# Banded attention: one query/key projection with partner rows exchanged by DMA, and a probability copy between two pairs of exponentials

## The diff under test

The exchanged copies of the query and key weights and biases are gone; the weights that a group loads for queries and keys shrink from 8 to 4 blocks of 128 columns. A unit is now two pairs of heads by 512 tokens, and each group has four (queries, then keys, of each half of the tokens). ScalarE lifts a unit from PSUM to SBUF and adds the bias; four DMAs on the SyncE queue write it to a second tile with each head's two 32-row halves exchanged; GpSimd multiplies that by sine and adds the cosine product, which VectorE now takes from the lifted tile. There are two buffers of each tile. The units move to other steps of the pipeline (steps 3, 4, 7 and 0 of eight, values at 1 and 2), and the head starts one step earlier. On ScalarE, the copy of the previous block's turned probabilities moves from ahead of the four exponentials to between the first two and the last two.

```diff
 @block.sync
...
-                    sp.wait_ge(projected, ONE + b * NU + g * 8)
-                    sp.dma_start(w_qk[:], weights[:, 0:8 * P]).then_inc(qk_loaded, 16)
+                    sp.wait_ge(projected, ONE + b * NU + g * 4)
+                    sp.dma_start(w_qk[:], weights[:, 0:4 * P]).then_inc(qk_loaded, 16)
                     sp.wait_ge(v_projected, ONE + b * 2 * G + 2 * g)
...
+                    for u in range(4 * g, 4 * g + 4):
+                        sp.wait_ge(lifted, ONE + b * NU + u + 1)
+                        for half in range(4):
+                            to, of = half * 32, (half ^ 1) * 32
+                            sp.dma_start(qk[to:to + 32, u % 2, :, :], lifted_qk[of:of + 32, u % 2, :, :]).then_inc(swapped[u % 2], 16)
 @block.gpsimd
                 def add_rotation(u):
+                    _, c, _ = unit(u)
+                    pool.wait_ge(swapped[u % 2], ONE + (b * (NU // 2) + u // 2 + 1) * 64)
+                    nc.gpsimd.tensor_tensor(qk[:, u % 2, :, :], qk[:, u % 2, :, :],
+                                            sin[:, None, tokens(c)].to_broadcast([P, 2, CH]), ALU.mult).then_inc(turned, 1)
+                    pool.wait_ge(turned, ONE + b * NU + u + 1)
                     pool.wait_ge(rotated, ONE + b * NU + u + 1)
...
-                    nc.gpsimd.tensor_tensor(qk[:, u % NQK, :], rope[:, u % 2, 0, :], rope[:, u % 2, 1, :], ALU.add).then_inc(qk_ready, 1)
+                    nc.gpsimd.tensor_tensor(qk[:, u % 2, :, :], qk[:, u % 2, :, :], rope[:, u % 2, :, :], ALU.add).then_inc(qk_ready, 1)
...
-                for u in range(0, NU, 4):
-                    for stage, at in ((add_rotation, u), (add_rotation, u + 1), (split_queries, u), (split_queries, u + 1),
-                                      (add_rotation, u + 2), (add_rotation, u + 3)):
-                        stage(at)
-                    if u % 8:
-                        scatter.step(pool, b * G + u // 8)
+                for u in range(0, NU, 2):
+                    add_rotation(u)
+                    add_rotation(u + 1)
+                    split_queries(u)
+                    if u % 4:
+                        scatter.step(pool, b * G + u // 4)
 @block.tensor
                 def project(u):
...
-                    for half in range(2):
-                        at = ((kind * 2 + pair) * 2 + half) * P
-                        ins = nc.tensor.matmul(banks[:, half, :], w_qk[:, at:at + P], xnb[:, tokens(c)], start=True, stop=True)
+                    for pair in range(2):
+                        at = (kind * 2 + pair) * P
+                        ins = nc.tensor.matmul(banks[:, pair, :], w_qk[:, at:at + P], xnb[:, tokens(c)], start=True, stop=True)
 @block.vector
                 def rotate(u):
...
-                    for half, table in ((0, cos), (1, sin)):
-                        at = g % G * NB0 + (kind * 2 + pair) * 2 + half
-                        ins = nc.vector.scalar_tensor_tensor(rope[:, u % 2, half, :], banks[:, half, :], biases[:, at:at + 1],
-                                                             table[:, tokens(c)], ALU.add, ALU.mult)
-                    ins.then_inc(rotated, 1)
+                    nc.vector.tensor_tensor(rope[:, u % 2, :, :], lifted_qk[:, u % 2, :, :], cos[:, None, tokens(c)].to_broadcast([P, 2, CH]),
+                                            ALU.mult).then_inc(rotated, 1)
...
-                    for what, u in units_at(s - 2, last):
+                    for what, u in units_at(s - 3, last):
                         if what == "qk" and unit(u)[2]:
                             split_keys(u)
...
-                    for what, u in units_at(s, last):
+                    for what, u in units_at(s - 1, last):
                         if what == "qk":
                             rotate(u)
 @block.scalar
+                def lift(u):
+                    g, _, kind = unit(u)
+                    act.wait_ge(projected, ONE + b * NU + u + 1)
+                    act.wait_ge(swapped[u % 2], ONE + (b * (NU // 2) + u // 2) * 64)
+                    act.wait_ge(rotated, ONE + b * NU + max(u - 1, 0))
+                    act.wait_ge(k_lo_ready if u % 2 else q_lo_ready, ONE + b * NU // 2 + u // 2)
+                    for pair in range(2):
+                        at = g % G * NB0 + kind * 2 + pair
+                        ins = nc.scalar.activation(lifted_qk[:, u % 2, pair, :], pair_of(("qk", u), last)[:, pair, :], ACT.Identity,
+                                                   bias=biases[:, at:at + 1])
+                    ins.then_inc(lifted, 1)
...
-                    for stage, m in ((keep_scale, s - 3), (keep_turned, s - 1)):
-                        if is_block(m, last):
-                            stage(m)
-                    for what, u in units_at(s - 1, last):
+                    if is_block(s - 3, last):
+                        keep_scale(s - 3)
+                    if is_block(s, last):
+                        exponentiate(s, 0)
+                    if is_block(s - 1, last):
+                        keep_turned(s - 1)
+                    if is_block(s, last):
+                        exponentiate(s, 1)
+                    for what, u in units_at(s, last):
+                        (lift if what == "qk" else keep_values)(u)
+                    for what, u in units_at(s - 2, last):
                         if what == "qk":
                             keep_high(u)
-                    if is_block(s, last):
-                        exponentiate(s)
-                    for what, u in units_at(s, last):
-                        if what == "v":
-                            keep_values(u)
```

More of the change, by code:

```diff
@@ L29 @@
 CH = 512
-QKV = 8 * P + GH * HD
-NB0 = 10
+QKV = 4 * P + GH * HD
+NB0 = 6
 HI, LO = 24, 25
@@ L184, in _ @@
                 for k in range(2 * G):
-                    at = k // 2 * NB0 + 8 + k % 2
+                    at = k // 2 * NB0 + 4 + k % 2
                     ins = nc.tensor.matmul(ps[:, 3, 0:D], biases[:, at:at + 1].to_broadcast([P, P]), wo[:, k, :],
@@ L220, in banded_attention @@
     xnb = sb("a0_xnb", [P, S])
-    w_qk, w_v = sb("a0_w_qk", [P, 8 * P]), sb("a0_w_v", [P, GH * HD])
+    w_qk, w_v = sb("a0_w_qk", [P, 4 * P]), sb("a0_w_v", [P, GH * HD])
     rope = sb("a0_rope", [P, 2, 2, CH])
-    NQK = 4
-    qk = sb("a0_qk", [P, NQK, CH])
+    qk, lifted_qk = sb("a0_qk", [P, 2, 2, CH]), sb("a0_lifted_qk", [P, 2, 2, CH])
     q_hi, q_lo = sb("a0_q_hi", [P, 2, S], F32R), sb("a0_q_lo", [P, 2, S], F32R)
@@ L236, in banded_attention @@
     projected, rotated, qk_ready = sem("a0_projected"), sem("a0_rotated"), sem("a0_qk_ready")
+    lifted, turned = sem("a0_lifted"), sem("a0_turned")
+    swapped = [sem(f"a0_swapped{j}") for j in range(2)]
     hi_ready, q_lo_ready, k_lo_ready = sem("a0_hi_ready"), sem("a0_q_lo_ready"), sem("a0_k_lo_ready")
@@ L244, in banded_attention @@
     NB = G * TB
-    NU = G * 8
-    HEAD, LOOP, TAIL = range(-4, TB), range(TB, NB + TB), range(TB, NB + 4)
+    NU = G * 4
+    HEAD, LOOP, TAIL = range(-5, TB), range(TB, NB + TB), range(TB, NB + 4)
     def unit(u):
-        return u // 8, u // 4 % 2, u // 2 % 2, u % 2
-    def split_before(u):
-        return u // 4 * 2 + u % 2
+        return u // 4, u // 2 % 2, u % 2
     def is_block(m, last):
@@ L259, in units_at @@
     def units_at(s, last):
-        first, r = {4: 0, 5: 2, 0: 4, 1: 6}, s % 8
-        g = (s + 4) // 8 if r >= 4 else s // 8
+        kind, g, n = {3: ("qk", (s + 5) // 8, 0), 4: ("qk", (s + 5) // 8, 1), 7: ("qk", (s + 5) // 8, 2), 0: ("qk", s // 8, 3),
+                      1: ("v", s // 8, 0), 2: ("v", s // 8, 1)}.get(s % 8, ("", -1, 0))
         if g < 0 or last and g >= G:
             return []
[L265 to L270, removed]
+        return [(kind, g * (4 if kind == "qk" else 2) + n)]
+    uses = [[use for s in range(-5, stop) for use in ([("score", s)] if is_block(s, last) else []) + units_at(s, last)]
             for last, stop in ((False, LOOP.stop), (True, TAIL.stop))]
@@ L300, in _ @@
                     weights = qkv_dram[:, g, :]
-                    sp.wait_ge(projected, ONE + b * NU + g * 8)
-                    sp.dma_start(w_qk[:], weights[:, 0:8 * P]).then_inc(qk_loaded, 16)
+                    sp.wait_ge(projected, ONE + b * NU + g * 4)
+                    sp.dma_start(w_qk[:], weights[:, 0:4 * P]).then_inc(qk_loaded, 16)
                     sp.wait_ge(v_projected, ONE + b * 2 * G + 2 * g)
-                    sp.dma_start(w_v[:], weights[:, 8 * P:]).then_inc(v_loaded, 16)
+                    sp.dma_start(w_v[:], weights[:, 4 * P:]).then_inc(v_loaded, 16)
+                    for u in range(4 * g, 4 * g + 4):
[3 more added lines that the diff above has]
+                            sp.dma_start(qk[to:to + 32, u % 2, :, :], lifted_qk[of:of + 32, u % 2, :, :]).then_inc(swapped[u % 2], 16)
         @block.gpsimd
@@ L309, in add_rotation @@
                 def add_rotation(u):
```

(57 more changed lines are left out.)

## The program it belongs to

```python
def _apply_rope(x):
    ...
    x1, x2 = jnp.split(x, 2, axis=-1)
    rot = jnp.concatenate([-x2, x1], axis=-1)
    return x * cos + rot * sin
...
q = _apply_rope(proj(Wq, bq))
k = _apply_rope(proj(Wk, bk))
v = proj(Wv, bv)
...
scores = jnp.einsum('bhnqd,bhnkd->bhnqk', qb, kcat) * scale
...
scores = jnp.where(valid[None, None], scores, jnp.asarray(-1e+30, scores.dtype))
attn = jax.nn.softmax(scores, axis=-1)
ctx = jnp.einsum('bhnqk,bhnkd->bhnqd', attn, vcat)
merged = ctx.reshape(b, NH, s, HD).transpose(0, 2, 1, 3).reshape(b, s, NH * HD)
return merged @ Wo.T + bo
```

## The kernel as it stood

| | |
|---|---|
| Time before, median of 3 runs | 2430.23 us (2429.1 to 2432.05) |
| Time of the profiled execution | 2432.61 us |
| Span of the profiled execution | 2430.9 us |
| Mean granted TensorE clock | 0.921 |
| TensorE matmul busy (PE) | 2026.0 us, 83% |
| VectorE busy (DVE) | 1524.4 us, 63% |
| ScalarE busy (ACT) | 1312.6 us, 54% |
| GpSimd busy (POOL) | 578.8 us, 24% |
| Projection of queries and keys (L357) on PE | 255.8 us busy, records from 80.3 to 867.9 us |

### Profiler output for the unedited kernel

How to read it: one execution, slowest core, us unless ns; L and a number is a source line. 1 busy time by engine, 2 the same in 40 slices (tenths; PEclk the granted TensorE clock), 3 DMA queues, 4 the chain that set the end, 5 groups by cost and what they waited for, 6 DMA issues and landing times. The chain is left out here.

```text
span 2430.9 us, 44702 instructions
## 1 busy us (share of the span) xinstructions
PE 2026.0 (83%) x12912; PEld 1200.7 (49%) x12913; DVE 1524.4 (63%) x3338; ACT 1312.6 (54%) x3127; POOL 578.8 (24%) x624
## 2 busy tenths in 40 slices
PE   4599989998999979999324899999999999995991
PEld 4367666666666766666222333343343334332770
DVE  5577767776777762222353987877777787760331
ACT  1255545555555555555201376777677677774440
POOL 0334334343343411111465003000300210000115
PEclk6799999999999999999656699999999999998996
DMA  8000001000000011111210000000000000001112
GB/s 267 27 17 17 17 18 31 18 16 18 16 30 19 17 37 40 39 39 39 71 43 8 1 1 10 1 2 2 10 1 2 1 10 1 1 1 72 42 45 75
DMA packets 53803, 67.99 MB, mean 28 GB/s; under 512 B 9313, under 2 KB 42977, under 8 KB 52962
## 3 DMA queue, kind: packets, MB, share of 16 engines
q1 hardware_dynamic: 43618, 45.03, 5.8%
q0 software_dynamic: 9984, 20.47, 2.8%
HBM read 41.35 MB, written 24.12 MB: 27 GB/s over the span
## 5 line engine op out<-in xcount | busy, mean ns | idle before, releaser
L1252 DVE TENSOR_REDUCE a_halfmax<-ps 128x2 f32<-128x1024 f32 x512 | 601.4, 1219 | 133.9 <-PE ps L1139 132.1
L1362 ACT ACTIVATE a_probT<-ps 128x512 f32<-128x512 f32 x1024 | 544.4, 602 | 248.2 <-PE ps L1192 247.3
L1192 PE MATMUL ps<-a_qm,a_padded 64*128 64x512 f32 x1024 | 362.5, 445 | 28.6 <-ACT a_padded L1315 18.0
L1192 PEld LDWEIGHTS ps<-a_qm,a_padded 64*128 64x128 f32 x1024 | 160.1, 186 | 328.8 <-ACT a_probT L1362 276.0
L1139 PE MATMUL ps<-a_padded,a_qs 64*128 64x512 f32 x1024 | 284.3, 475 | 44.4 <-DVE a_halfmax L1252 24.5
L357 PE MATMUL ps<-a_xnb,a_w_qk 128*128 128x512 f32 x512 | 255.8, 625 | 36.0 <-DMA a_w_qk<-in_qkv 19.8
L1202 PE MATMUL ps<-a_probT,a_vaug 128*32 128x512 f32 x2048 | 275.0, 609 | 0.7 <-ACT a_probT L1362 0.7
L535 ACT ACTIVATE a_prob<-a_masked,a_negmax 128x256 f32<-128x256 f32 (+1 forms) x512 | 247.1, 485 | 14.6 <-DVE a_negmax L467 14.6
L316 POOL TENSOR_TENSOR a_qk<-a_rope 128x512 f32<-128x512 f32 x128 | 163.3, 1288 | 359.5 <-DVE a_rope L450 358.6
L805 POOL DMA_DIRECT2D rows_out<-e_y x120 | 64.7, 539 | 654.1 <-DVE e_y L890 314.9
L544 ACT COPY a_probT<-ps 128x512 f32<-128x512 f32 x112 | 65.6, 586 | 253.3 <-PE ps L390 253.3
(11 more groups left out here) (186 smaller groups left out, 3316.3 us busy)
## 6 DMA issues: line engine op xcount, KB each, us to landing
a_w_qk<-in_qkv SPq DMA_DIRECT2D x16, 512.0 KB, 3.6
e_xt<-rows_in SPq DMA_DIRECT2D x120, 64.0 KB, 1.8
rows_out<-e_y POOLq DMA_DIRECT2D x120, 64.0 KB, 1.8
rows_in<-n_zeros SPq DMA_DIRECT2D x1, 4864.0 KB, 29.2
up<-in_up SPq DMA_DIRECT2D x2, 2048.0 KB, 14.5
down<-in_down SPq DMA_DIRECT2D x2, 2048.0 KB, 7.3
rows_in<-n_zeros SPq DMA_DIRECT2D x1, 2816.0 KB, 38.6
x<-in_x SPq DMA_DIRECT2D x8, 256.0 KB, 5.3
```

The costliest lines, as they stand in the source:

```text
L1192: nc.tensor.matmul(line_bank(n), padded[rows, k % G, HEADS[i] % 2, kt * P:(kt + 1) * P], qm[rows, k % 2, qc * CH:(qc + 1) * CH], start=Tru ...
L1252: nc.vector.tensor_reduce(halfmax[:, k % 2, t, pair::2, c], banks, AX.X, ALU.max, negate=True).then_inc(dve_free, 1)
L1362: nc.scalar.activation(probT[:, u % NPB, :], line_bank(n), ACT.Exp, scale=HD1 ** -0.5).then_inc(line_free, 1)
```

## On the chip

The edit cost 1.7% of the run time.

| | before | changed |
|---|---|---|
| Time, median | 2431.03 us (4 runs, 2429.1 to 2432.05) | 2470.46 us (4 runs, 2469.57 to 2478.49) |
| Ratio to before, 95% interval | | 1.017 (1.015 to 1.019) |
| PE busy | 2026.0 us | 1942.2 us |
| DVE busy | 1524.4 us | 1480.8 us |
| ACT busy | 1312.6 us | 1380.6 us |

A forecast was written before the change was run, and what follows sets the result against it. TensorE was taken to bound the first attention: 126 us saved, less 32 us of half-group waits, 24 at borders and 5 for a longer head, gave 65 us, so 2365 us, range 2315 to 2410.

The forecast's parts named there:

- TensorE bounds the stage, so 256 records of 0.49 us are worth 126 us: First attention, query and key projections: TensorE sets the end, so halving its 512 records saves 126 us.
- ScalarE's 5 us and GpSimd's 10 us more per group both fit: a group takes 47 us, and 39 would remain: First attention, each group: added lifts (near 5 us) and sine products (some 10 us) fit beside TensorE's work.
- the sum: Whole kernel: 126 us saved less 32, 24 and 5 us leaves a gain of 65 us, so 2365 us.
- Some 13 us from lift to split keys, against four steps of 5 us; 1 us of waiting per half-group, 32 us: First attention, a unit's way to its scores: some 13 us plus queueing; 1 us waiting at 32 half-groups, 32 us.
- 8 us at three borders for the next sequence's tokens, 24 us: Borders between sequences: first projection waits for GpSimd's token copy, about 8 us at each of three, 24 us.
- A longer head costs about 5 us: Head of the first attention: it grows longer, taking about 5 us off the gain.
- Slower if the chain over DMA and GpSimd misses its steps by 5 us per half-group, 2490 us: First attention: chain misses its four steps by 5 us per half-group, 160 us of waits, about 2490 us; slower 0.09.

## Afterwards

### Why the prediction was wrong

The prediction was 2365 us, a gain of 65; the change cost 39. Two terms failed: the price of the work taken off TensorE, and the work put on ScalarE and GpSimd, which was priced at nothing because it fits beside TensorE's.

**Main cause.** Taking half of the query and key projections off TensorE is worth 77 us and not 126 (the kernel before with only the second projection left out: 2356 us against 2433), and all the rest of the change costs 116 us, net, which it does as waits between engines. Measured from one scale copy of ScalarE to another and against that reduced kernel, some 60 us of this lie in the five groups of steps beside the borders between sequences, 34 in nine groups in the middle of sequences, the rest at the head, in the first group and at the end. Two causes are shown. At each border TensorE waits 11 us for GpSimd to copy the next sequence's tokens: with that copy moved ahead of the last query split and scatters, 28 us came back. And VectorE's widening copy of the softmax reciprocals, in the middle of a ring of waits over ScalarE and VectorE, is held by GpSimd's longer instructions: with it on ScalarE, 27 us came back, and 70 with both moves, which made the kernel 1.3% faster than before. The other 46 us, between that kernel's -31 and the -77 of the removal alone, were not taken apart; no run took the lifts off ScalarE. The first group, 57 us in the changed kernel and 47 to 54 in every variant of it, is not explained.

**"TensorE bounds the stage, so 256 records of 0.49 us are worth 126 us."** The first half held for the kernel before, the size failed, in two ways. Leaving the exchanged projections out shortened TensorE's busy time by 102 us (2026.0 to 1924.1), as the records that stay take 0.56 us each and not 0.49. And the waits ahead of the projections grew by 27 us (14.6 to 41.8, of which 21.4 for VectorE's masks): where an engine is busy for 183 of 200 us, the 17 us left do not show how close the next chain stands.

**"ScalarE's 5 us and GpSimd's 10 us more per group both fit: a group takes 47 us, and 39 would remain."** This step failed as a mechanism. It added busy times and compared them with TensorE's. (A group of eight steps took 49.0 to 50.5 us in the middle of sequences, not 47.) In the changed kernel no engine is busy for more than 156 of 200 us, or 137 of 170 between two borders, and yet those groups take 48.8 us. The steps there are set by a ring that holds no TensorE work: ScalarE's scale copy, VectorE's normalisation, reciprocal, widening copy and first mask, ScalarE's four exponentials and one copy, then a lift (2 x 0.67 us) or a rounding (1.04 us), and the next scale copy, 5.7 to 5.8 us in a step without a projection. In 16 steps in a row between two borders, with and without a projection, ScalarE stood idle for 1.2 to 2.8 us each until the first mask was done, and VectorE's masks hardly ever waited for TensorE (3.9 us in the whole stage). With half of the remaining projections left out too, which took another 43 us off TensorE's busy time, the groups in the middle took about 51 us and not less than 48.8; the 18 us that this gained came from the borders and the first group. Reordering VectorE's part of the ring did not give what the ring alone would promise: with the masks first the kernel took 16 us more, as TensorE then waited for the widening copy, and with reciprocal and widening copy first 18 us less, where 50 to 100 were expected, and the nine middle groups only 4. So the ring is what the engines wait on, but what each of its links costs was shown for the widening copy alone.

**What the sum left out: GpSimd holds VectorE.** In the kernel before, the 67 widening copies that met no tensor instruction of GpSimd took 0.29 to 0.30 us each, and the 61 that began under one 0.64 to 1.40. In the changed kernel the 51 that began under one took 1.36 on the mean and up to 2.22; the mean of all rose from 0.55 to 0.75. With the copy ahead of the normalisation, one that started at 501.00 us ended at 503.25, just behind a sine product that ended at 503.09. The change gave GpSimd instructions of 2.3 to 3.4 us instead of 1.3, and gave VectorE a rotation that reads two tiles in SBUF where it had read PSUM. The Trainium skill (SBUF — State Buffer, "Who interferes with whom") has it that a VectorE copy in a two-port mode, or a VectorE instruction with two SBUF inputs, and a GpSimd instruction that reads SBUF share one pair of ports that the first to start keeps to its end. The trace agrees: 0.29 us alone against 2.25, and the same copy on ScalarE took 0.40 or 0.41 us each time. The amount of GpSimd's work does not settle the loss: with the sine product left out altogether (182 us of GpSimd's work) the kernel came only 6 us closer, and the copy took 0.92 us on the mean. In one step of that run the sum that stayed began 0.4 us before the copy and held it for 2.13 us.

**"Some 13 us from lift to split keys, against four steps of 5 us; 1 us of waiting per half-group, 32 us."** The chain was longer and the waits were not there. The exchange took 4.2 us from the lift's end to the landing of its last DMA, not 3.6, and the way from lift to split keys 14 to 18 us. But ScalarE's roundings waited for GpSimd's sum only 2 times of 64, 10 us in all, and TensorE's scores for split keys only once, for 14 us. VectorE's 69.5 us of waiting for rounded keys are the rounding's place at the end of ScalarE's step, so part of the ring and not of a late exchange.

**"8 us at three borders for the next sequence's tokens, 24 us."** Right in mechanism, low in size: 11.1 us each, 33.3 in the sum, 28 us back when the copy is moved. The projections behind the wait also ran at a lower clock: from 280 to 290 us the granted clock was 0.65 (1.00 in the next 10 us), after 11 us without a matmul, and the first four records took 3.78 us, against 1.98 for four just after.

**"A longer head costs about 5 us."** About right: the first scale copy came at 118.5 us, and at 111.4 in the kernel before with its second projection left out.

**"Slower if the chain over DMA and GpSimd misses its steps by 5 us per half-group, 2490 us."** The side was right and the way was not: no such misses appear, and that its 2490 us lies near the 2470 measured is luck.

**The moved probability copy** had no price in the sum. Put back ahead of the exponentials, the kernel took some 16 us more, so the move is not what costs.

### What to carry to other kernels

When work leaves the busiest engine, look for the ring that comes next: follow one step from an instruction to its next occurrence through the in-order queues, and price what the change adds to each engine by whether it stands in that ring, not by whether its busy time fits. A cheap probe is to leave the same work out again: if nothing comes back, the engine is no longer the limit. Before lengthening GpSimd's instructions, see which SBUF copies and two-input instructions of VectorE stand in such a ring, and try those on ScalarE. And in an in-order queue, put what the next stage waits for ahead of work that nobody waits for, as with the token copy and the scatters here.

### What the runs showed of the hardware that was not expected

A VectorE copy of 0.29 us took 2.25 us beside a GpSimd product, and the hold goes both ways: GpSimd's sine product took 2.37 us beside VectorE's masks, which read PSUM, and 3.18 us where it began 0.25 us after VectorE's rotation. On ScalarE the same widening copy took 0.40 us with a GpSimd product running. Moving the copy there moved the hold: VectorE's key split, 1.2 us at its shortest, rose from 1.54 to 2.08 us on the mean. Less work can also make steps longer: with the sine product or half of the projections left out, groups in the middle of a sequence took about 51 us instead of 48.8. The starts of GpSimd's instructions fall elsewhere then; that this is the reason in every step was not shown.
